# Two stacked self-attention layers: rewritten engine orders, native stage-0 energies, and shift rows written into q and k

### Which function is being tuned?

```python
q = einsum('rc,bcn->brn', Wq, xf) + bq      # 16 x 1024
k = einsum('rc,bcn->brn', Wk, xf) + bk      # 16 x 1024
v = einsum('oc,bcn->bon', Wv, xf) + bv      # 128 x 1024
attn = softmax(einsum('bri,brj->bij', q, k), axis=2)   # 1024 x 1024
x = gamma * einsum('bcj,bij->bci', v, attn) + x
```

### What does the change do?

- The orders of all five engines are written out use by use, and each ring use names its PSUM tile (last number); the tiles are no longer taken in turn. Waits are derived from the position in these orders.
- Stage 0's q and k are projected by native float32 matmuls, once in each stacking, and its energies are native float32 matmuls of 16 rows (`qk_raw`, `swapped_raw`). The masked fp32r form, for its transposed energies alone, is made by GpSimd.
- `q_shifted` and `k_twice` and their four copies a stage are gone. The shift rows are written into `qk` and `qk_swapped` themselves, of which there are three sets instead of two.
- In stage 0 the shift rows are made and placed in two halves of the queries (`BY_HALVES`).
- The product of a cut tile is in two uses: PH (high attention with both parts of v) and PV (low attention with the high part of v).
- All low parts of attention are made by GpSimd; before, three cuts of the last stage were VectorE's.
- The zero matmuls are 10 at the start and 31 among the uses, before 8 and 46.

```diff
-WARM_UP = 8
-KEEP_WARM = (0, 0, 2, 2, 2, 2, 2, 2, 2, 2, 2, 2, 2, 2, 2, 2, 2, 2, 2, 2, 2, 2, 2, 2, 2)
-QK_SETS = 3
+QK_LIVE = 3
+V_LIVE = 2
+WARM_UP = 10
+BY_HALVES = (0,)
...
+PE_ORDER = """
+raw.0.0.0 raw.0.1.1 QK.1.0.2 E.0.2.0 E.0.1.1 warm.0.8 E.0.0.2 E.0.3.0 warm.0.2 E.0.4.1 warm.0.1 E.0.5.2 E.0.7.0
+warm.0.2 E.1.6.1 warm.0.3 E.1.4.2 warm.0.3 shift.0.0.0 warm.0.2 E.1.7.1 warm.0.1 E.0.6.0 V.0.0.2 ET.0.3.1 warm.0.1
+E.1.3.0 warm.0.1 E.1.2.2 QK.2.0.1 ET.0.1.0 warm.0.3 shift.0.1.2 ET.0.2.0 warm.0.1 E.1.5.1 warm.0.1 E.1.0.2 V.1.0.0
+ET.0.0.1 warm.0.2 ET.0.7.2 PH.0.3 E.1.1.1 ET.0.5.0 E.2.2.2 PV.0.0 E.2.6.0 PH.0.2 E.2.4.1 QK.3.0.2 shift.1.1.0
...
+PH.7.4 ET.7.1.0 PH.6.5 ET.7.3.2 PH.6.6 PV.6.4 PV.6.6 PV.6.5 PV.6.7 ET.7.2.1 ET.7.0.0 ET.7.6.2 ET.7.5.1 PH.7.1 PH.7.3
+PH.7.2 PV.7.3 PV.7.0 PV.7.1 PV.7.2 ET.7.4.0 ET.7.7.2 PH.7.5 PH.7.6 PH.7.4 PV.7.7 PV.7.5 PV.7.6 PV.7.4
+"""
...
+DVE_ORDER = """
+mask.1.0 max.0.2 stack.1.0 max.0.1 max.0.0 max.0.3 max.0.4 max.0.5 max.0.7 max.1.6 max.1.4 rows.0.0 max.1.7 max.0.6
+v32.0.0 max.1.3 max.1.2 mask.2.0 stack.2.0 rows.0.1 max.1.5 max.1.0 v_lo.0.0 v32.1.0 max.1.1 max.2.2 max.2.6 max.2.4
...
-            def copy_qk(s):
-                sp.wait_ge(*stacked(s))
-                at_least(sp, et_mm, TILES * (s - 1))
-                a, q2, k2 = (t[s % 2][:].bitcast(fp32) for t in (qk, q_shifted, k_twice))
-                for half in (0, 64):
-                    sp.dma_start(q2[half:half + 64, :], a[0:64, :]).then_inc(twice[s % 2], 16)
-                    sp.dma_start(k2[half:half + 64, :], a[64:128, :]).then_inc(twice[s % 2], 16)
...
+            def place_shift(s, h):
+                tiles = tiles_of(s, h)
+                sp.wait_ge(shift_in_rows, nth_rows[s, h])
+                sp.wait_ge(swapped[s], 32)
+                if s > 0:
+                    sp.wait_ge(e_mm, all_of(nth_e, s))
+                for half, q_rows in zip((0, 64), qk_of(s)):
...
+            def project_raw():
+                pe.wait_ge(weights_loaded, 16)
+                for h in range(2):
+                    part = slice(h * HALF, (h + 1) * HALF)
+                    pe.wait_ge(x0_loaded[h], 16)
+                    for n, made in ((LAYER0, raw_mm), (LAYER0_SWAPPED, raw_swapped_mm)):
+                        nc.tensor.matmul(ring_tile("raw", 0, n)[:, part], weights[:, n * P:(n + 1) * P],
+                                         x_all[:, 0, part], start=True, stop=True).then_inc(made, 1)
...
             def energies(s, i):
+                if s == 0:
+                    (q_over_k, k_over_q), deep = (qk_raw, swapped_raw), RD
...
+                else:
+                    (q_over_k, k_over_q), deep = qk_of(s), 64
+                    pe.wait_ge(swapped[s], 32)
                 wait_for_ring(pe, "E", s, i)
-                nc.tensor.matmul(to[:, 0:HALF], qk[p][0:64, rows], qk_swapped[p][0:64, 0:HALF],
+                nc.tensor.matmul(to[:, 0:HALF], q_over_k[0:deep, rows], k_over_q[0:deep, 0:HALF],
                                  start=True, stop=True)
...
             def energies_transposed(s, k):
-                if k == 0:
-                    pe.wait_ge(shift_placed, 32 * (s + 1))
+                pe.wait_ge(shift_placed[s][k // SLOTS if s in BY_HALVES else 1], 32)
...
+            def times_v_high(s, k):
+                p, c = s % V_LIVE, 2 * PAIRS[k] - NATIVE
+                wait_for_out(s, k)
+                wait_for_hi(pe, s, k)
+                add_product(("PH", s, k), [(v[p][:, c + n], attn_hi[:, k - 1, n]) for v in (v_hi, v_lo) for n in range(2)])
...
+                else:
+                    pe.wait_ge(lo_made, nth_lo[s, k])
+                    passes = [(v_hi[p][:, c + n], attn_lo[:, k - 1, n]) for n in range(2)]
+                add_product(("PV", s, k), passes).then_inc(pv_mm, 1)
```

More of the change, by code:

```diff
@@ new lines, with read @@
+"""
+SP_ORDER = """
+swap.1.0 swap.0.0 place.0.0 place.0.1 swap.2.0 place.1.1 swap.3.0 place.2.1 swap.4.0 place.3.1 swap.5.0 place.4.1
+swap.6.0 place.5.1 store.4.0 swap.7.0 store.4.1 place.6.1 store.5.0 store.5.1 place.7.1 store.6.0 store.6.1
+store.7.0 store.7.1
+"""
+def read(order):
+    uses = []
+    for word in order.split():
+        what, s, i, *tile = word.split(".")
+        uses.append((what, int(s), int(i), *(int(t) for t in tile)))
+    return uses
+PE_USES, ACT_USES, DVE_USES, POOL_USES, SP_USES = (
+    read(order) for order in (PE_ORDER, ACT_ORDER, DVE_ORDER, POOL_ORDER, SP_ORDER))
@@ L89 @@
[L89 to L101, removed]
@@ L116, with layer, counts @@
[L116 to L127, removed]
+def layer(s):
+    return s // B
+def counts(uses, what):
+    return {use[1:3]: n + 1 for n, use in enumerate(use for use in uses if use[0] == what)}
 def build_attention_layers(nc, x_in, weights_in, late_in, out):
@@ L197, in build_attention_layers @@
-        lo_made = {engine: sem(f"lo_made_{engine}") for engine in ("vector", "gpsimd")}
-        x_half_made, pv_mm, x_made, stored = sem("x_half_made"), sem("pv_mm"), sem("x_made"), sem("stored")
+        hi_made = {engine: sem(f"hi_made_{engine}") for engine in ("scalar", "gpsimd")}
+        lo_made = sem("lo_made")
+        pv_mm, x_half_made, x_made, stored = sem("pv_mm"), sem("x_half_made"), sem("x_made"), sem("stored")
         block = ctx.enter_context(nc.Block())
-        def at_least(engine, semaphore, value):
-            if value > 0:
-                engine.wait_ge(semaphore, value)
@@ L207, in layer @@
-        def layer(s):
-            return s // B
-        def hi_on(s, k):
[L212 to L229, removed]
@@ L230, in build_attention_layers @@
-        lo_turns = {"vector": [(s, k) for what, s, k in in_order(DVE_FIRST, DVE_STEP)
-                               if what == "cut" and lo_on(s, k) == "vector"],
-                    "gpsimd": [(s, k) for what, s, k in in_order(POOL_FIRST, POOL_STEP)
-                               if what == "cut" and lo_on(s, k) == "gpsimd"]}
-        def wait_for_hi(engine, s, k):
-            by = hi_on(s, k)
-            engine.wait_ge(hi_made[by], hi_turns[by].index((s, k)) + 1)
-        def wait_for_lo(engine, s, k):
-            by = lo_on(s, k)
-            engine.wait_ge(lo_made[by], lo_turns[by].index((s, k)) + 1)
@@ new lines, in build_attention_layers @@
+        nth_qk, nth_v, nth_shift = (counts(PE_USES, what) for what in ("QK", "V", "shift"))
+        nth_max, nth_finish = counts(DVE_USES, "max"), counts(DVE_USES, "finish")
+        nth_mask, nth_stack = counts(DVE_USES, "mask"), counts(DVE_USES, "stack")
+        nth_v32, nth_v_lo, nth_rows = (counts(DVE_USES, what) for what in ("v32", "v_lo", "rows"))
+        nth_sum, nth_attn = counts(ACT_USES, "sum"), counts(ACT_USES, "attn")
+        nth_log, nth_v_hi = counts(ACT_USES, "log"), counts(ACT_USES, "v_hi")
@@ new lines, in build_attention_layers, with all_of @@
+        nth_hi = {"scalar": counts(ACT_USES, "hi"), "gpsimd": counts(POOL_USES, "hi")}
+        nth_lo = counts(POOL_USES, "lo")
+        def all_of(nth, s, indices=range(TILES)):
+            return max(nth[s, i] for i in indices)
+        def hi_on(s, k):
+            return next(engine for engine, nth in nth_hi.items() if (s, k) in nth)
+        def wait_for_hi(engine, s, k):
+            engine.wait_ge(hi_made[hi_on(s, k)], nth_hi[hi_on(s, k)][s, k])
+        ring_uses = [use for use in PE_USES if len(use) == 4]
@@ new lines, in ring_tile, with wait_for_ring @@
+        def ring_tile(what, s, i):
+            return next(ring[use[3]] for use in ring_uses if use[:3] == (what, s, i))
+        def wait_for_ring(engine, *use):
+            n = next(n for n, other in enumerate(ring_uses) if other[:3] == use)
+            earlier = [other for other in ring_uses[:n] if other[3] == ring_uses[n][3]]
+            if not earlier:
+                return
+            what, s, i, _tile = earlier[-1]
+            if what == "ET":
+                engine.wait_ge(attn_made, nth_attn[s, i])
+            elif what == "E":
+                engine.wait_ge(sum_made, nth_sum[s, i])
+            elif what == "V":
+                engine.wait_ge(v32_made, nth_v32[s, 0])
+            elif what == "QK":
+                engine.wait_ge(qk_made, nth_stack[s, 0])
+            elif what == "raw":
+                engine.wait_ge(raw_made if i == 0 else raw_swapped_made, 2)
+            else:
+                engine.wait_ge(shift_in_rows, nth_rows[s, i])
@@ new lines, in qk_of, with tiles_of, both, max_column @@
+        def qk_of(s):
+            return qk[s % QK_LIVE], qk_swapped[s % QK_LIVE]
+        def tiles_of(s, h):
+            return range(SLOTS * h, SLOTS * (h + 1)) if s in BY_HALVES else range(TILES)
+        def stacked(s):
+            return (raw_stacked, 1) if s == 0 else (qk_made, nth_stack[s, 0])
+        def both(t, s, h):
+            return t[s][:, 2 * tiles_of(s, h).start:2 * tiles_of(s, h).stop]
+        def max_column(s, i):
+            at = i + i // SLOTS * SLOTS if s in BY_HALVES else i
+            return neg_max[s][:, at:at + 1]
@@ L299, in place_shift @@
```

(189 more changed lines are left out.)

373 lines of the change are left out of this document (163 added, 210 removed), and 10 rows, old and new, of tables (PE_FIRST, PE_STEP).

### Where does the old version spend its time?

The page is one execution under the profiler, slowest core; times in us unless marked ns, Lnnn a source line. Parts: engine busy times, 40 slices in busy tenths (PEclk is TensorE's granted clock), DMA queues, the critical chain, the costliest instruction groups (busy, mean ns, idle before and its releaser), DMA issues.

```text
span 217.2 us, 3218 instructions
## 1 busy us (share of the span) xinstructions
PE 193.1 (89%) x1212; PEld 119.2 (55%) x1214; DVE 162.7 (75%) x161; ACT 160.2 (74%) x237; POOL 139.6 (64%) x80
## 2 busy tenths in 40 slices
PE   7697897979899999999899989998997999779392
PEld 2552222448465746665666666666655766547280
DVE  2499996659798888878896889687967791769802
ACT  2227797799799978997899789978999896592000
POOL 2000001597969966998689967996699789859200
PEclk9699999999999999999999999999999999999978
DMA  5862300093093007500660057004808001501011
GB/s 156 336 151 45 97 0 6 0 220 75 5 209 81 6 0 174 116 6 0 156 137 3 2 137 157 3 0 118 175 3 195 3 0 61 188 0 48 4 45 48
DMA packets 6143, 17.18 MB, mean 79 GB/s; under 512 B 1008, under 2 KB 1392, under 8 KB 6128
## 3 DMA queue, kind: packets, MB, share of 16 engines
q1 hardware_dynamic: 6128, 16.98, 31.1%
HBM read 2.69 MB, written 2.10 MB: 22 GB/s over the span
## 4 chain that ended last, share of the span: by engine, by line
PE 66%; DVE 24%; DMA 3%; ACT 3%; issue 2%; SPq 1%
PE out_psum L645 31%; DVE neg_max L484 7%; PE ring L621 7%; PE ring L598 7%; PE ring L587 6%; PE ring L573 6%; DVE masked_hi L453 4%; DVE qk L461 4%; PE out_psum L646 4%; DVE attn_hi L502 3%; DMA x_all<-x_in 2%; DVE v_lo L479 2%; PE out_psum L653 2%; DVE x_all L515 2%; DVE x_all L518 1%
## 5 line engine op out<-in xcount | busy, mean ns | idle before, releaser
L341 POOL TENSOR_TENSOR attn_lo<-attn,attn_hi 128x1024 fp32r<-128x1024 f32 x45 | 107.6, 2398 | 21.8 <-ACT attn_hi L395 19.4
L484 DVE TENSOR_REDUCE neg_max<-ring 128x1 f32<-128x1024 f32 x64 | 75.1, 1217 | 13.4 <-PE ring L600 13.1
L389 ACT ACTIVATE attn<-ring 128x1024 f32<-128x1024 f32 x64 | 62.9, 1024 | 20.3 <-PE ring L623 20.3
L370 ACT ACTIVATE ring<-ring,neg_max 128x1024 f32<-128x1024 f32 x64 | 69.9, 1092 | 9.5 <-DVE neg_max L484 9.5
L336 POOL TENSOR_SCALAR attn_hi<-attn 128x1024 fp32r<-128x1024 f32 x29 | 30.8, 1064 | 36.8 <-ACT attn L389 36.8
L645 PE MATMUL out_psum<-attn_hi,v_hi 64*128 64x512 f32 x96 | 30.9, 402 | 6.1 <-DVE x_all L518 6.1
L645 PE MATMUL out_psum<-attn,v 64*128 64x512 f32 x64 | 30.2, 591 | 1.2 <-issue 1.2
L646 PE MATMUL out_psum<-attn_hi,v_hi 64*128 64x512 f32 x96 | 30.9, 402 | 0.0
L646 PE MATMUL out_psum<-attn,v 64*128 64x512 f32 x64 | 30.2, 592 | 0.0
L646 PE MATMUL out_psum<-attn_hi,v_lo 64*128 64x512 f32 x96 | 30.2, 394 | 0.0
L645 PE MATMUL out_psum<-attn_hi,v_lo 64*128 64x512 f32 x96 | 30.2, 394 | 0.0
(11 more groups left out here) (53 smaller groups left out, 323.2 us busy)
## 6 DMA issues: line engine op xcount, KB each, us to landing
q_shifted<-qk SPq DMA_DIRECT2D x16, 256.0 KB, 4.8
k_twice<-qk SPq DMA_DIRECT2D x16, 256.0 KB, 5.4
qk_swapped<-qk SPq DMA_DIRECT2D x14, 256.0 KB, 3.4
out_dram<-x_all SPq DMA_DIRECT2D x8, 256.0 KB, 2.2
x_all<-x_in SPq DMA_DIRECT2D x3, 512.0 KB, 7.4
x_all<-x_in SPq DMA_DIRECT2D x2, 256.0 KB, 4.0
late<-late_in SPq DMA_DIRECT2D x1, 384.0 KB, 6.6
q_shifted<-shift_rows SPq DMA_DIRECT2D x16, 8.0 KB
```

The lines of the kernel that those rows point to most:

```text
L341: nc.gpsimd.tensor_tensor(attn_lo[:, k - 1], attn[:, k], attn_hi[:, k - 1].bitcast(fp32), ALU.subtract).then_inc(lo_made["gpsimd"], 1)
L370: nc.scalar.activation(e[:], e[:], ACT.Exp, bias=neg_max[s % 2][:, i:i + 1], accum_out=row_sum[s % 2][:, i:i + 1]).then_inc(sum_made, 1)
L389: nc.scalar.activation(attn[:, k], ring_tile("ET", s, k)[:].rearrange("p (a n) -> p a n", a=2), ACT.Exp).then_inc(attn_made, 1)
L484: nc.vector.tensor_reduce(neg_max[s % 2][:, i:i + 1], ring_tile("E", s, i)[:], axis=AX.X, op=ALU.max, negate=True).then_inc(max_made, 1)
```

### What were the times without the change?

| | us |
|---|---|
| median of 3 runs | 218.53 |
| lowest, highest | 217.39, 219.21 |
| the profiled execution's own time | 219.12 |
| its span in the profile | 217.2 |
| TensorE busy | 193.1 (89%) |
| VectorE busy | 162.7 (75%) |
| ScalarE busy | 160.2 (74%) |
| GpSimd busy | 139.6 (64%) |

### What was expected?

TensorE was taken to bound the kernel from about 41 us, after a fill. From 218.5 us, 5 (fill), 3 (accumulator wait) and 1.5 (q and k wait) were subtracted to give 209 us, range 202 to 216.

### Did it help?

New time over old: 0.9472, so faster.

| | before | after |
|---|---|---|
| median, us | 218.87 (4 runs) | 207.19 (4 runs) |
| lowest, highest, us | 217.39, 220.05 | 206.87, 207.69 |
| span of the profiled execution, us | 217.2 | 205.0 |
| TensorE busy, us | 193.1 | 192.7 |
| TensorE idle (span less busy), us | 24.1 | 12.3 |

The changed kernel is faster: ratio 0.9472, 95% interval 0.9408 to 0.9535. TensorE is busy as long as before and idle for half as long.

What follows compares the result with a forecast made beforehand.

Steps and rivals of the forecast that it cites:

- First energies sooner: Fill: four native matmuls (3.6 us) and one bias step of about 0.65 us bring energies at about 11.1 us, 3.2 us earlier.
- Native energies cost nothing in the fill: Fill: two passes a tile instead of one, about 0.86 us, stay under VectorE's 1.2 us for a maximum.
- First transposed energies 5 us sooner, at 29.2 us: Fill: shift rows at about 25.7 us against 30.66, first transposed energies at about 29.2 against 34.18, worth 5 us.
- TensorE has products to do as soon as attention arrives: End of the fill: with transposed energies 5 us sooner, TensorE can start products once attention is there.
- Middle and tail: TensorE's waits: 3 us back from 6.1 us for x_all, 1.5 us from 3.5 us for the next q and k.
- The products ahead of GpSimd's subtraction: Middle: products without the low part can go ahead of GpSimd's 2.4 us subtraction; no separate gain given.
- GpSimd with every cut: All 48 cuts, 18.6 us of a 22 us stage, on GpSimd: may give some time back in the tail.
- the slower case: Fixed order makes engines wait, above all GpSimd: 0.5 us a stage, 6 us in tail, fill's gain lost; 223 us.
- The copies that go: The copies removed were off the path, so no time was counted for them.

### Why was the prediction right in time and direction, and where steps missed?

The forecast was 209 us (202 to 216), from 5 us in the fill, 3 us from TensorE's wait for the output accumulator, and 1.5 us from its wait for q and k. The kernel took 207.19 us, before 218.87.

**Main cause.** The new orders of the engines are the gain, not the rewritten computation. With the old orders put back, and stage 0's native energies contracted over 64 rows so that TensorE's clock is full, the changed program takes 218.77 us, the time of the kernel before. With the new orders and the same 64 rows it takes 204.27. The orders are worth 14.5 us at equal clock, and the native energies of 16 rows give 2.9 us back. The new orders include stage 0's shift rows in two halves and thirteen fewer zero matmuls. Whether the old computation would gain as much by such orders was not tried.

**First energies sooner: near the mark by two errors.** The split projection was to be replaced by four native matmuls begun at about 7 us, with energies at about 11.1 us. They came at 10.52, before at 14.26. The projection took its 3.60 us but began at 5.28: in the kernel before, too, it began at 4.66, and 7.26 is where it went on after a wait for VectorE. Against this, the order puts stage 1's projection (1.9 us) ahead of the first energies.

**Native energies cost nothing in the fill: this step missed.** The prediction set 0.86 us a tile on TensorE against 1.2 us for VectorE's maximum, at full clock. The clock did not stay full: it was 0.73 on average from 20 to 30 us, at 1.2 GHz from about 18.6 to 25.5 us, with TensorE busy all the time. Passes then started 0.85 us apart instead of 0.43, so a tile took 1.7 us, more than VectorE's maximum. Over 64 rows instead of 16, nothing else changed, the clock stayed at 1.00 and the kernel took 204.27 us. In the old orders the same fall cost 4.9 us (223.71 against 218.77). And there the native tile was not free at full clock either: with its two zero matmuls it took 1.6 us, and the 2.5 us by which the energies came sooner were gone by the time of the shift rows (31.31 us, before 30.66).

**First transposed energies 5 us sooner, at 29.2 us: short by the clock.** They came at 31.11, 3.1 us sooner. With the clock held they came at 28.07, 6.1 sooner. The reasons given were in part others than those that held. At full clock in the old orders these energies came at 34.86 us, before at 34.18, so the shorter projection gave nothing here and the new order all of it. The prediction counted ten row maxima ahead of the shift rows instead of eleven. Nine stand ahead of the first half's, and the prediction did not say that the first transposed energies need this half alone.

**"TensorE has products to do as soon as attention arrives": wrong.** The first product came at 43.01 us, before at 41.17. It waited for the low part of v, for which the new orders leave a late place. What TensorE did in that time was other useful work, the projection of v for stage 1 and two more tiles of transposed energies, so the fill still paid. With the first stage's shift rows made at once for all queries the kernel took 215.26 us; that run also lost clock and was not reordered for it, so it does not give the worth of the halves.

**Middle and tail: the two waits did shrink, more than forecast, and not only by the order.** The wait for the accumulator fell from 6.1 to 1.2 us and that for q and k from 3.5 to 0.5, so 7.9 us came back where 4.5 were taken. The second is not a lack of q and k: transposed energies wait until VectorE has emptied a ring tile that holds them. It stayed at 4.0 us in the old orders, so the order removed it. Of the first, 3.73 us stood in the last stage, behind VectorE's own cuts of attention; with these on GpSimd and the old orders kept that wait was 1.68 us, so some 2 us are the program's. Waits for ScalarE grew from 1.4 to 4.4 us. At equal clock the old orders left TensorE idle for 20.6 us and the new for 12.3, and thirteen zero matmuls fewer are 4.5 us less busy time. Of 14.9 us of span, 5.3 were gained by the end of the first stage and 9.6 after it, most (5.6) in the first two images of the second layer.

**The products ahead of GpSimd's subtraction: not a gain by itself.** Moved ahead by one energy tile in the old orders, they made the kernel 5.5 us slower (224.26 against 218.77); TensorE's waits for ScalarE before energies rose from 0.2 to 5.0 us. Moved back in the new orders they cost 30.8 us (238.03 against 207.19), with the waits on ScalarE and a clock of 0.89 in one stretch. The order is one fitted whole.

**GpSimd with every cut: no loss in time, but no longer off the path.** It was named as the way to a slower kernel, and as a loss in the tail. It is busy 155.9 us (before 139.6), and TensorE waits for no low part that the list of its waits shows; in the old orders that wait was 1.2 us in all. But 15% of the chain of work that ended last is GpSimd's, where before it had no share. In the tail of the old orders the move paid, by the 2 us of the accumulator above. Whether VectorE could take some cuts back with profit in the new orders was not tried. (The terms named for the slower case, 0.5 us a stage, 6 us in the tail and the fill's 5 us lost, add up to 224 and not 223.)

**The copies that go, put at nothing: no run contradicts it.** They were gone in the run of the old orders at full clock, whose time is that of the kernel before.

The sum came near the time by luck in its terms: 2.9 us of clock were missed, and about 5 us of what the orders bring (14.5 against the 9.5 in the sum).

### What carries over to other kernels?

When one engine is near its full load and all run fixed orders, look for time in how the work of neighbouring stages is interleaved, above all at stage ends and at the tail, and count idle time of that engine stage by stage rather than its average. A fitted order can't be judged part by part: both edits of TensorE's order alone made the kernel slower, by 5.5 and 30.8 us, and in both TensorE then waited for ScalarE to release a buffer. Price a matmul form at both clock levels before putting many of few rows in a row, and read the granted clock of that stretch first.

### What did the runs show of the hardware that was not expected?

TensorE's granted clock fell to its lower level while TensorE was fully busy, during native float32 matmuls of 16 rows and 512 columns; the same with 64 rows kept it at 1.00. It cost 2.9 us in one order (207.19 against 204.27) and 4.9 in another (223.71 against 218.77). At full clock a native pass of 512 columns took 0.59 us with 16 rows and with 64, so the fewer rows save no time of their own.
